# Graph network: a message loop with six tiles per group, fp32 source comparison, and picking on ScalarE

## The edit

A group has six tiles, five gathered and one made by TensorE; there are 135 groups, the last of four tiles. The sums of two tiles lie in the two halves of the partitions of one block of PSUM. `ids`, one operand of the source comparison, is fp32 in place of fp16 (the other, `near`, stays fp16, the result bf16). The picking comparison moves from one VectorE instruction to two ScalarE passes, 1 - |row - target| cut at zero, in front of the other one-hot matrix. Loop bounds and wait counts follow.

```diff
-MT, MP, PARTS = 5, 4, 3
+MT, MP, PARTS = 6, 5, 3
...
-        ids = ph.sb("ids", [P, HB, P], FP16)
+        ids = ph.sb("ids", [P, HB, P])
         at_dst = [ph.ps(f"at_dst{p}", [P, 512]) for p in two]
-        sums = [ph.ps(f"sums{p}", [P, MP, P]) for p in two]
-        extra = [ph.ps(f"extra{p}", [P, 512]) for p in two]
+        sums = [ph.ps(f"sums{p}", [P, 4, P]) for p in two]
...
         @block.scalar
...
+            def make_pick(g, n, p):
+                act.wait_ge(dst_in[p], 16 * (n + 1))
+                if not (is_first(g, 0) or is_first(g, 1)):
+                    act.wait_ge(picked, g - 1)
+                mine = pick[p][:, 0:tiles(g), :].rearrange("p t e -> p (t e)")
+                nc.scalar.activation(mine, dst[p][:, 0:tiles(g), :].rearrange("p t e -> p (t e)"), ACT.Abs, scale=-1.0,
+                                     bias=sb["iota_col"][:, 0:1]).then_inc(off_pick, 1)
+                act.wait_ge(off_pick, g + 1)
+                nc.scalar.activation(mine, mine, ACT.Relu, scale=-1.0, bias=sb["ones"][:, 0:1]).then_inc(pick_ready, 1)
+
             def step(g, n, p):
...
                 if has(g + 1):
+                    make_pick(g + 1, n + p, 1 - p)
                     make_onehot(g + 1, 1 - p)
...
         @block.tensor
...
-                    o = sums[p][half, t, :] if t < MP else extra[p][half, 0:P]
+                    o = sums[p][half, t // 2, :]
                     mm = nc.tensor.matmul(o, msg[p][:, t, :], onehot[p][:, t, :], start=True, stop=True)
...
         @block.vector
         def _(dve):
-            def make_pick(g, n, p):
-                count = tiles(g)
-                dve.wait_ge(dst_in[p], 16 * (n + 1))
-                dve.tensor_scalar(pick[p][:, 0:count, :].rearrange("p t e -> p (t e)"),
-                                  dst[p][:, 0:count, :].rearrange("p t e -> p (t e)"),
-                                  sb["iota_col"][:, 0:1], None, ALU.is_equal).then_inc(pick_ready, 1)
-
             def make_source(g, n, p):
...
             def step(g, n, p):
                 join(g, n, p)
-                if has(g + 1):
-                    make_pick(g + 1, n + p, 1 - p)
                 if has(g + 2) and whole(g + 2):
                     make_source(g + 2, n + 1, p)
```

More of the change, by code:

```diff
@@ L72 @@
 assert TG * COLG == P and G % 2 == 0
-assert MG % 2 == 0 and 0 < MLAST <= MP and MP * D + PARTS * D <= 512 and PADN - SHIFT <= 2048 and SHIFT <= 2048
+assert MG >= 10 and MT % 2 == 0 and 0 < MLAST <= MP and MP * D + PARTS * D <= 512 and PADN - SHIFT <= 2048 and SHIFT <= 2048
 class Phase:
@@ L1821, in message_loop @@
         (pick_ready, source_ready, apart, onehot_ready, picked, pre_ready, msg_ready, sums_ready, added, pool_go,
-         acc_clear, part_step, parts_ready, id_step, ids_ready, sp_go) = (
+         acc_clear, part_step, parts_ready, id_step, ids_ready, sp_go, off_pick) = (
             ph.sem(n) for n in ("pick_ready", "source_ready", "apart", "onehot_ready", "picked", "pre_ready",
                                 "msg_ready", "sums_ready", "added", "pool_go", "acc_clear", "part_step",
-                                "parts_ready", "id_step", "ids_ready", "sp_go"))
+                                "parts_ready", "id_step", "ids_ready", "sp_go", "off_pick"))
         idx = [ph.sb(f"idx{p}", [P, MP], I32) for p in two]
@@ L1866, in run_steps @@
                 step(g, g // 2, g % 2)
-            with eng.Fori(2, MG // 2 - 2) as n:
+            with eng.Fori(2, (MG - 4) // 2) as n:
                 for p in two:
                     step(2 * n + p, n, p)
-            for g in range(MG - 4, MG):
+            for g in range((MG - 4) // 2 * 2, MG):
                 step(g, g // 2, g % 2)
@@ L1903, in _ @@
             nc.scalar.copy(ids[:], id_col[:].unsqueeze(2).to_broadcast([P, HB, P])).then_inc(ids_ready, 1)
+            make_pick(0, 0, 0)
             make_onehot(0, 0)
@@ L1920, in _ @@
                 gather(p, 0, p, True)
-            with pool.Fori(1, MG // 2 - 1) as n:
+            with pool.Fori(1, (MG - 2) // 2) as n:
                 for p in two:
                     gather(2 * n + p, n, p, False)
-            for p in two:
-                gather(MG - 2 + p, MG // 2 - 1, p, False)
+            for g in range((MG - 2) // 2 * 2, MG):
+                gather(g, g // 2, g % 2, False)
         @block.sync
@@ L1954, in _ @@
             load(1, 1, False)
-            with sp.Fori(1, MG // 2 - 1) as n:
+            with sp.Fori(1, (MG - 2) // 2) as n:
                 for p in two:
                     load(2 * n + p, p, False)
-            for p in two:
-                load(MG - 2 + p, p, False)
+            for g in range((MG - 2) // 2 * 2, MG):
+                load(g, g % 2, False)
         @block.tensor
@@ L1971, in choose @@
                                          parts[:, b, :, :].rearrange("p k d -> p (k d)"), start=(b == 0), stop=False)
-                pe.wait_ge(bwin_in[p], 80 * (n + 1) if whole(g) else 80 * n + 16 * MLAST)
+                pe.wait_ge(bwin_in[p], 16 * MT * (n + 1) if whole(g) else 16 * (MT * n + MLAST))
                 pe.wait_ge(pick_ready, g + 1)
@@ L2062, in _ @@
             dve.tensor_copy(parts[:, :, 1, :], rest[:]).then_inc(parts_ready, 1)
-            make_pick(0, 0, 0)
             dve.wait_ge(ids_ready, 1)
```

## The computation

```python
def _L3_gnn_ref(x, edge_index, W_msg, b_msg, W_upd, b_upd):
    source, target = (edge_index[0], edge_index[1])
    edge_feats = jnp.concatenate([x[source], x[target]], axis=-1)
    messages = jax.nn.relu(edge_feats @ W_msg + b_msg)
    agg_sum = jax.ops.segment_sum(messages, target, num_segments=num_nodes)
    ...
    updated = jax.nn.relu(jnp.concatenate([x, aggregated], axis=-1) @ W_upd + b_upd)
    return updated
```

## Baseline

| | before |
|---|---|
| time, median of 3 (lowest to highest) | 4638.81 us (4631.81 to 4643.07) |
| profiled execution: its time; its span | 4641.17 us; 4639.4 us |
| 3575 to 4600 us of the span (the message loop) | 1025.00 us |
| busy in it: PE, DVE, ACT, POOL | 794.37, 698.63, 461.22, 802.32 us |
| source comparison L2014, DVE, 3200 elements | x161, mean 1816 ns |
| picking comparison L2005, DVE, 640 elements | x162, mean 574 ns |
| reduction L2023 and join L2028, DVE | mean 350 and 421 ns |
| addition of a tile's sums L2042, DVE | mean 284 ns; four in a row 1.56 us |
| one-hot on ScalarE, second pass L1886, 640 elements | x162, mean 827 ns |

### Its profile

How to read it: one execution, slowest core, us unless ns; L and a number is a source line. 1 busy time by engine, 2 the same in 40 slices (tenths; PEclk the granted TensorE clock), 3 DMA queues, 4 the chain that set the end, 5 groups by cost and what they waited for, 6 DMA issues and landing times. The chain is left out here.

```text
span 4639.4 us, 110582 instructions
## 1 busy us (share of the span) xinstructions
PE 4116.1 (89%) x26911; PEld 2962.2 (64%) x26911; DVE 3620.5 (78%) x8396; ACT 2732.9 (59%) x6816; POOL 2500.0 (54%) x3912
## 2 busy tenths in 40 slices
PE   2999969699999999999999999999986777777876
PEld 1444444467777777777777777777765776776765
DVE  7999944488888888888888888888864766666765
ACT  1988810067777777777777777777752444444442
POOL 2000000066666666666666666666641777877774
PEclk9999969699999999999999999999985988888897
DMA  2222227297878877887887887787741333333332
GB/s 72 111 97 97 107 90 306 62 191 169 173 173 171 173 170 170 173 171 169 173 172 168 174 171 168 173 174 169 174 85 30 84 78 77 78 78 77 81 79 46
DMA packets 599025, 621.23 MB, mean 134 GB/s; under 512 B 260106, under 2 KB 440906, under 8 KB 595022
## 3 DMA queue, kind: packets, MB, share of 16 engines
q1 hardware_dynamic: 545640, 541.35, 49.1%
q0 software_dynamic: 47136, 75.82, 7.9%
q10 hardware_dynamic: 6150, 2.91, 0.2%
HBM read 565.59 MB, written 54.15 MB: 134 GB/s over the span
## 5 line engine op out<-in xcount | busy, mean ns | idle before, releaser
L1381 POOL DMA_INDIRECT attn_rows<-x_twice,attn_idx x808 | 849.4, 1051 | 252.2 <-issue 238.0
L1915 POOL DMA_INDIRECT msg_rows<-a_rows,msg_idx x647 | 804.7, 1244 | 321.3 <-issue 179.3
L1413 POOL TENSOR_TENSOR acc_den<-acc_den,attn_sums 128x254 f32 x808 | 554.0, 686 | 211.5 <-POOL acc_den L1413 158.1
L1322 ACT CAST attn_z_hi<-attn_z 128x512 fp32r<-128x512 f32 x808 | 496.7, 620 | 116.4 <-DVE attn_z L1721 110.6
L1721 DVE TENSOR_TENSOR attn_z<-attn_xt,attn_sh 128x512 f32<-128x512 f32 x808 | 546.7, 697 | 20.4 <-ACT attn_xt L1299 6.4
L1726 DVE TENSOR_TENSOR attn_z_lo<-attn_z,attn_z_hi 128x512 fp32r<-128x512 f32 x808 | 561.6, 695 | 0.2
L1415 POOL MEMSET acc_den<- 128x6664 f32 x1 | 5.7, 5651 | 875.3 <-POOLq L100 875.3
L1970 PE MATMUL msg_at_dst<-msg_parts,msg_source 128*128 128x192 bf16 x4025 | 421.8, 270 | 19.2 <-DVE msg_parts L2067 19.2
L1975 PE MATMUL msg_at_dst<-msg_bwin,msg_pick 128*128 128x64 f32 x1616 | 226.9, 292 | 219.9 <-DVE msg_pick L2005 197.8
L1970 PEld LDWEIGHTS msg_at_dst<-msg_parts,msg_source 128*128 128x128 bf16 x4025 | 378.4, 108 | 60.8 <-issue 34.2
L1894 ACT ACTIVATE msg_msg<-msg_pre 128x320 f32<-128x320 f32 x162 | 76.1, 470 | 549.5 <-DVE msg_pre L2028 528.1
(11 more groups left out here) (338 smaller groups left out, 10761.7 us busy)
## 6 DMA issues: line engine op xcount, KB each, us to landing
attn_sh<-in_edge_sh SPq DMA_DIRECT2D x404, 640.0 KB
attn_qwin<-q_rows SPq DMA_DIRECT2D x808, 64.0 KB
counts<-chunk SPq DMA_DIRECT2D x15, 3100.0 KB, 9.2
chunk_late<-counts SPq DMA_DIRECT2D x15, 3100.0 KB, 10.4
attn_dst<-dst_near SPq DMA_DIRECT2D x202, 128.0 KB
attn_feat<-in_edge_feat SPq DMA_DIRECT2D x404, 64.0 KB, 2.2
msg_bwin<-b_rows SPq DMA_DIRECT2D x808, 32.0 KB
msg_dst<-dst_near SPq DMA_DIRECT2D x161, 160.0 KB, 3.0
```

The lines of the kernel that those rows point to most:

```text
L1322: nc.scalar.copy(z_hi[p][:, c, :], z[:, c % 2, :]).then_inc(high_sb, 1)
L1381: pool.indirect_dma_start(rows[p][:, t, :], None, dram["x_twice"], bass.IndirectOffsetOnAxis(ap=idx[p][:, t:t + 1], axis=0)).then_inc(rows ...
L1413: pool.tensor_tensor(window, window, sums[p][:, :, t, 1:P], ALU.add).then_inc(added, 1)
L1915: pool.indirect_dma_start(rows[p][:, t, :], None, dram["a_rows"], bass.IndirectOffsetOnAxis(ap=idx[p][:, t:t + 1], axis=0)).then_inc(rows_ ...
```

## Timing with the edit

Run time went up by 3.6%.

The changed kernel takes 4802.99 us (median of 4 runs, 4801.49 to 4810.11) against 4635.31 us (4630.33 to 4643.07) in the same session: a ratio of 1.0363, 95% interval 1.0344 to 1.0383. It is 168 us slower. The profiled execution has a span of 4799.7 us.

The account below looks back on a forecast made before the run. GpSimd's gathers were taken to bound the message loop: 135 groups of 8.7 us make 1175 us against 1025 us before, 150 us slower. The forecast was 4785 us, range 4600 to 4870 us.

Parts of the forecast that it names:

- GpSimd's gathers set the pace: Message loop before: four gathers of 1.244 us, each with 0.30 us of issue, make 6.2 us of a 6.3 us group.
- picking comes off VectorE: Message loop: VectorE loses the picking comparison, but is not the limit, so no time was credited for it.
- A slow fp32 instruction with two SBUF operands holds a gather: Start of loop: gathers under two fp32 subtractions end 0.82 us after them, so a longer comparison should hold a gather longer.
- the sign: Whole kernel: slower, at a chance of 0.73, against 0.23 for faster and 0.04 for within 0.3%.
- The comparison takes about 3.5 us: VectorE's source comparison in the loop: 3200 elements in about 3.5 us, from a subtraction of 1600 in 1.81 us.
- The held gather costs 2.5 us a group: Message loop: one of five gathers is stretched, raising a group from 6.2 us to 8.7 us, within 8.4 to 9.6.
- The held gather starts about 0.9 us into the comparison: Message loop: delay x between 0 and 1.24 us, with 8.7 us a group chosen because the index copy comes late.
- the group read before: Loop before: comparison from 4004.59 to 4006.41 us; the gather begun at 4005.12 ends at 4007.23, 0.82 us after it.
- ScalarE can take the picking: Message loop: ScalarE gains two passes of about 1 us and stays below GpSimd's pace.
- The other side: Message loop: no hold by the fp32 comparison, VectorE at 6.9 us a group, 930 us in all, kernel 4540 us; faster: 0.23.

## Afterwards

### Why the prediction was right

The kernel is slower because the fp32 source comparison on VectorE, which reads both operands from SBUF, holds one of GpSimd's gathers in each group until it ends. The fp16 comparison held one too, but it is half as long: the held gather took 2.10 us on average before and 3.46 us after. GpSimd sets the pace of the loop, so the longer hold comes straight out in the time. With the comparison alone put back to fp16, the kernel takes 4585.9 us in place of 4803.0: that is 217 us for the fp32 operand, more than the whole loss of 168 us. With the comparison left fp32 and equally long, but one operand read from PSUM, no gather is held and the kernel takes 4532.3 us.

Point by point:

- *GpSimd's gathers set the pace; picking comes off VectorE, which is not the limit.* Right as to the pace. The gathers and the pauses between them fill the loop: 1181 of 1183 us after, 1015 of 1018 us before, and VectorE waited for gathered rows at nearly every join (275 us after). But moving picking did have an effect: without it the source comparison starts 0.40 us after the start of the join and no longer 0.80 us, and so ends sooner for the gather that it holds. With the fp16 comparison, the held gather took 2.10 us on average where picking was on VectorE and 1.85 us where it was not (six tiles a group there).
- *A slow fp32 instruction with two SBUF operands holds a gather as a fast fp16 one does.* Right, and this decided the sign. It was read from two subtractions at the start of the loop, each 1.8 us for 1600 elements, with gathers under them that ended 0.82 us after them. In the loop after, one gather starts under each of the 134 comparisons and ends 0.81 to 0.83 us after it. The Trainium skill, "SBUF — State Buffer", section "Who interferes with whom", says that a VectorE instruction with two SBUF inputs contends with a GpSimd instruction that reads SBUF. The traces agree for a gather, with 3.40 us when both operands lie in SBUF and 0.94 us when one lies in PSUM. That it is the gather's reading of its indices that waits is argued from this, and no run isolates it.
- *The comparison takes about 3.5 us.* It takes 3.484 us.
- *The held gather costs 2.5 us a group, which makes 8.7 us a group and 1175 us of loop.* Right in size: the mean gather of 1.447 us lies 0.50 us above an unheld one, and five of them make 2.5 us. The loop measured 1183 us. Of the 18 us by which the forecast of 4785 us was low, 15 lie there: the loop after is 8 us longer than forecast, mostly because an unheld gather with its pause is 1.25 us and not 1.24, and the loop before was taken as 1025 us where it is 1018.
- *The held gather starts about 0.9 us into the comparison because the index copy that starts a group is late.* The step that failed, though its number came out near. No gather of the loop after waited for that copy: the 67 pauses that the profile puts down to it are 0.30 to 0.31 us, like all the others, and by the kernel's code only the first gather of a group waits for indices, while the held one is the third of its group in 129 of 134 cases. GpSimd runs on without waiting, and the comparison starts under it: the join starts 1.56 us (median) after GpSimd is done with the last gather of a group, when the rows have landed, the comparison 0.41 us after that, and the third gather of the next group 2.81 us after the same point, 0.84 us into the comparison. All held gathers start 0.85 us into it on average. In the group read before, the delay was 0.53 us, since picking came first and the comparison started 0.80 us after the join. So the 0.9 us, which was a choice within a range, held by luck: the delay grew because picking left VectorE, and the sum had given that no effect.
- *ScalarE can take the picking, two passes of about 1 us.* Right: 0.93 us each, and ScalarE is busy 678 of 1185 us in the loop.
- *The other side: without the hold, VectorE would set the pace at 6.9 us a group and the kernel would take 4540 us.* The sum was right and its condition was not met. With one operand in PSUM, which removes the hold, a group took 6.6 to 6.8 us, VectorE's own work, and the kernel 4532 us.

So the change holds a gain and a loss. Six tiles a group and picking on ScalarE together give 52 us, as the variant with the comparison back in fp16 shows; the fp32 operand takes back 217. How the 52 us divide is an estimate from the two traces: 27 more gathers at 1.25 us with their pause cost 34 us, 27 fewer holds of 1.16 us save 31, and 134 holds that are each 0.25 us shorter save 34. Some 13 us more are six pauses of GpSimd, of 2 to 3 us each, that the kernel before has and this variant has not; their cause stays open. So about two thirds of the gain seem to come from the earlier comparison.

### What to carry to other kernels

When GpSimd issues gathers back to back, look at the VectorE instruction that runs under each gather that is longer than the others: if the gather ends a fixed time after that instruction, shorten it or take one of its operands from PSUM, and do not expect a slower number format to set the gather free. A change that bundles a gain with such a hold is best taken apart, since here the one line on the type outweighed all the rest. Work moved off VectorE can pay even while the gathers set the pace, if it stood ahead of the instruction that holds a gather, as picking did here. Once the hold was gone, the next limit was VectorE's own work.

### What was not expected of the hardware

An operand in PSUM costs the comparison nothing: 3484 ns for 3200 elements with both operands in SBUF, 3484 ns with one in PSUM. And the hold goes one way in the loop after: each of the 134 comparisons began while an earlier gather was under way, and all took 3482 to 3487 ns. A 1.82 us conversion with a single SBUF operand, at the start of the same loop, held nothing; the gather that started under it took 0.95 us:

```profile
3568.11 1.82 DVE L2064 CAST msg_parts<-msg_rest 128x1600 bf16<-128x1600 f32 x1
...
3569.19 0.95 POOL L1926 DMA_INDIRECT msg_rows<-a_rows,msg_idx  x1 [0.30 <-issue]
```

The granted clock of TensorE, a mean over stretches at its two levels (1.2 and 2.4 GHz), was 0.88 of the upper one before (3575 to 4600 us), 0.79 in the slower loop (3575 to 4760 us) and 0.89 to 0.90 from 3700 to 4300 us with the operand in PSUM. In the slower loop TensorE's picking products waited 371.5 us for ScalarE. That wait alone does not explain the clock: with only the fp32 operand put into the kernel before, the clock was 0.76 to 0.80 from 3700 to 4300 us, and the wait for picking 191.6 us, no more than the 197.8 us before. The cause stays open. The clock is not what sets the time, since the gathers and their pauses fill the loop.
